# Weighing V every second step in a double burst, with three probability buffers and V in 17 columns per head

**Profiler page.** One profiled execution on the slowest core, in us unless ns is written; L12 is line 12 of the kernel. 1 busy time (PEld: TensorE's weight loads), 2 busy tenths in 40 slices (PEclk: granted clock), 3 DMA queues, 4 the chain that ended last, 5 costly groups with the idle time before them and its releaser, 6 DMA issues.

```text
span 1504.3 us, 24761 instructions
## 1 busy us (share of the span) xinstructions
PE 1315.6 (87%) x8744; PEld 647.2 (43%) x8744; DVE 1117.8 (74%) x3284; ACT 772.9 (51%) x1106; POOL 332.1 (22%) x291
## 2 busy tenths in 40 slices
PE   2579989898998999989998999989998999989965
PEld 2224334444553445444544445544454445534434
DVE  5588767878778787778777787778878687768513
ACT  1216656465545565546564565445654565555630
POOL 5300330116001350015301260013501062010103
PEclk9769989999999999999999999999999999999987
DMA  2770286506762175604864086511865057520141
GB/s 86 135 147 30 62 151 120 111 11 128 152 143 59 44 156 118 137 29 90 149 144 101 1 148 167 112 55 55 148 144 107 29 110 145 114 87 11 36 117 38
DMA packets 99468, 147.73 MB, mean 98 GB/s; under 512 B 17608, under 2 KB 53896, under 8 KB 99344
## 3 DMA queue, kind: packets, MB, share of 16 engines
q1 hardware_dynamic: 99344, 146.15, 45.5%
HBM read 102.31 MB, written 34.62 MB: 91 GB/s over the span
## 4 chain that ended last, share of the span: by engine, by line
PE 62%; DVE 26%; issue 5%; DMA 3%; POOL 1%; SPq 1%; ACT 1%; DVEq 0%; ACTq 0%; POOLq 0%
PE sm L996 15%; PE u L1029 13%; PE st L1013 11%; DVE sm L735 8%; DVE mx L739 5%; DVE xn L721 4%; PE sc L963 3%; PE sc L978 3%; PE sc L983 3%; PE sc L942 2%; PE st L1011 2%; PE sc L935 2%; DVE mx L735 2%; PE sc L939 2%; PE sc L946 2%
## 5 line engine op out<-in xcount | busy, mean ns | idle before, releaser
L633 ACT ACTIVATE prob<-st 128x1024 f32<-128x1024 f32 (+3 forms) x768 | 590.4, 813 | 431.6 <-PE st L1013 428.1
L735 DVE CUSTOM_DVE_ANT_0 sm<-sm,mask_qk 128x128 f32<-128x128 f32 (+3 forms) x1024 | 484.0, 511 | 145.1 <-PE sm L996 138.9
L996 PE MATMUL sm<-ks,qs 96*128 96x512 bf16 (+3 forms) x1536 | 457.7, 339 | 118.4 <-DVE mx L735 78.3
L1013 PE MATMUL st<-qs,ks 99*128 99x512 bf16 (+3 forms) x1536 | 414.9, 332 | 0.6 <-ACT prob L633 0.5
L739 DVE TENSOR_REDUCE mx<-sm 128x1 f32<-128x512 f32 x512 | 336.2, 686 | 55.0 <-PE sm L996 53.3
L1029 PE MATMUL u<-prob,vs 128*32 128x512 f32 (+3 forms) x3072 | 329.2, 502 | 3.0 <-ACT us L621 2.7
L996 PEld LDWEIGHTS sm<-ks,qs 96*128 96x128 bf16 x1536 | 138.4, 98 | 411.3 <-DVE mx L735 220.5
L1011 PE MATMUL st<-mask_kq,ident_b 128*128 128x128 bf16 x1024 | 209.3, 224 | 7.7 <-DMA qs<-mrow 7.7
L1013 PEld LDWEIGHTS st<-qs,ks 99*128 99x128 bf16 x1536 | 151.4, 100 | 119.7 <-issue 21.5
L524 POOL TENSOR_TENSOR rstd<-var,half 128x8 f32<-128x8 f32 x16 | 26.3, 1643 | 656.2 <-DVE var L715 656.2
L735 DVE DVE_READ_ACCUMULATOR2_ANT mx<- 128x1 f32 x1024 | 142.6, 139 | 0.0
(11 more groups left out here) (124 smaller groups left out, 1038.7 us busy)
## 6 DMA issues: line engine op xcount, KB each, us to landing
parts_scratch<-parts SPq DMA_DIRECT2D x32, 768.0 KB, 7.4
qs<-parts_scratch SPq DMA_DIRECT2D x192, 128.0 KB, 4.7
ks<-parts_scratch SPq DMA_DIRECT2D x192, 128.0 KB, 7.4
w<-L_ffn_W_dram SPq DMA_DIRECT2D x16, 1024.0 KB, 5.3
xa<-L_attn_x_dram SPq DMA_DIRECT2D x8, 1024.0 KB, 5.7
uc<-us SPq DMA_DIRECT2D x128, 64.0 KB, 2.4
w<-L_attn_x_dram SPq DMA_DIRECT2D x8, 1024.0 KB, 5.7
w<-inv_scratch SPq DMA_DIRECT2D x16, 512.0 KB
```

Source lines behind the costliest of these rows:

```text
L633: nc.scalar.activation(prob[:, n % 2, 2 * pair:2 * pair + 2, q0:NQ], st[:, pair, :, q0:NQ], ACT.Exp, scale=SCALE).then_inc(s["exped"], 1)
L735: last = nc.vector.tensor_tensor_reduce(out=scores, in0=scores, in1=mask_qk[:, NQ - w:NQ], scale=1.0, scalar=LOWEST, op0=ALU.add, op1=ALU. ...
L996: last = mm(sm[:, n % 2, j * w:(j + 1) * w], qs[0:ROWS, h, qb * P:(qb + 1) * P], ks[0:ROWS, h, k0:k0 + w], start=True, stop=True)
L1013: last = mm(st[:, pair, j, q0:NQ], ks[:, h, kb * P:(kb + 1) * P], qs[:, h, qh * NQ + q0:(qh + 1) * NQ], start=not diagonal, stop=True, ski ...
```

**Starting point.**

- time, median of 3 runs (lowest to highest): 1510.31 us (1508.25 to 1513.42)
- the profiled execution: its time, its span: 1506.01 us, 1504.3 us
- TensorE (PE) busy: 1315.6 us, 87%
- its weight loads (PEld): 647.2 us, 43%
- VectorE (DVE) busy: 1117.8 us, 74%
- ScalarE (ACT) busy: 772.9 us, 51%
- GpSimd (POOL) busy: 332.1 us, 22%
- mean granted TensorE clock: 0.957

**Task.**

```python
h = _layernorm(x, axis=-1) * (1 + ca) + sa
c_q = h @ W_dq;  Q = (c_q @ W_uq).reshape(Bx, Sx, N_HEADS, D_K)
c_kv = h @ W_dkv
K = (c_kv @ W_uk).reshape(Bx, Sx, N_HEADS, D_K)
V = (c_kv @ W_uv).reshape(Bx, Sx, N_HEADS, D_K)
scores = jnp.einsum('bqhd,bkhd->bhqk', Q, K) / math.sqrt(D_K)
scores = jnp.where(causal, scores, -jnp.inf)
attn = jax.nn.softmax(scores, axis=-1)
out = jnp.einsum('bhqk,bkhd->bqhd', attn, V).reshape(Bx, Sx, N_HEADS * D_K)
x = x + ga * (out @ W_o)
h = _layernorm(x, axis=-1) * (1 + cb) + sb
h1 = jnp.einsum('gmh,goh->gmo', xg, W1) + b1[:, None, :]   # xg: h in 8 groups
h2 = jnp.einsum('gmo,gho->gmh', h1, W2) + b2[:, None, :]
x = x + gb * h2
```

**Change tried.** TensorE weighs V only in even slots, and then for the two steps before, one right behind the other (16 matmul instructions where there were 8); the last two steps of the whole run follow the loop. `prob` has three buffers in place of two, and the waits on its use count three. V has 17 columns per head (16 and the ones) in place of 32, so that the other 15 rows of each head in `u` are no longer written, and VectorE zeroes `u` once. The estimate in `columns` counts the double burst in even slots and nothing in odd ones, with a higher cap, which moves maximum tiles among slots. `u_out` of a batch entry's last step moves into the first slot of the next.

```diff
@@ -52,6 +52,8 @@
     QH = S // NQ
     ROWS = 6 * DK
     VC = 32
+    VD = DK + 1
+    NB = 3
     SCALE = DK ** -0.5
 
 
@@ -151,7 +153,10 @@
         qh, kb = steps[slot % NST]
         diagonal = kb // QB == qh
         width = NQ - (max(kb - qh * QB, 0) * P)
-        attention = GH * (width + diagonal * P) + 4 * width
+
+        burst = 0 if slot % 2 else sum(4 * (NQ - max(k - q * QB, 0) * P) for q, k in
+                                       (steps[(slot - 2) % NST], steps[(slot - 1) % NST]))
+        attention = GH * (width + diagonal * P) + burst
         task = {"down": 4 * KD * NQ, "up": 4 * NQ, "v": 4 * 2 * D, "w12": 4 * KO * D, "attn_out": 4 * 2 * KD * D,
                 "ffn": 4 * 2 * KD * D}
         tensor = attention + sum(task.get(entry[0], NQ) for _, entry in slot_tasks[slot % NSL])
@@ -159,7 +164,7 @@
         task = {"max_t": 1300, "w12": 400, "bias": 800, "attn_out": 1300, "ffn": 600}
         vector = sum(task.get(entry[0], 0) for _, entry in slot_tasks[slot % NSL])
         vector += sum(cost for cost, slots in VECTOR_SLOTS if slot % NSL in slots)
-        return max(min(tensor, 8000) - vector, 500)
+        return max(min(tensor, 10000) - vector, 500)
 
     def maxima_of(slot):
         g0 = (slot + LEAD) // NST
@@ -228,12 +233,12 @@
         parts = sb("parts", [P, 2, 3, S], BF16)
         qs = sb("qs", [ROWS + 3, H, S], BF16)
         ks = sb("ks", [ROWS + 3, H, S], BF16)
-        vs = sb("vs", [P, T, H, VC])
+        vs = sb("vs", [P, T, H, VD])
         mx = sb("mx", [P, 2, GH, T])
         mx2 = sb("mx2", [P, 2, GH, T - QB])
         mrow = sb("mrow", [GH * T, 2, 3, P], BF16)
         mrow_r = sb("mrow_r", [GH * T, P])
-        prob = sb("prob", [P, 2, GH, NQ])
+        prob = sb("prob", [P, NB, GH, NQ])
         us = sb("us", [P, 2, S])
         uc = sb("uc", [P, KD, S])
         sums = sb("sums", [P, P])
@@ -387,7 +392,7 @@
                 sp.wait_ge(s["parts_stored"], a * 64 + (t + 1) * 32 + 32)
 
                 if not isinstance(a, int) or a > 0:
-                    sp.wait_ge(s["probs_used"], a * NSL - (NSL - (g + 1) * NST) + 2)
+                    sp.wait_ge(s["probs_used"], a * NSL - (NSL - (g + 1) * NST) + NB)
                 for w in range(2):
                     for block, part in enumerate((Q_PART, K_PART)[w]):
                         sp.dma_start((qs, ks)[w][block * DK:(block + 1) * DK, g * GH:(g + 1) * GH, :],
@@ -514,9 +519,7 @@
                                     pattern=[[-1, P]], channel_multiplier=1).then_inc(s["pool_const"], 1)
             nc.gpsimd.affine_select(out=mask_kq[:], in_=zeros, compare_op=ALU.is_ge, fill=MASKED, base=0,
                                     pattern=[[1, P]], channel_multiplier=-1).then_inc(s["pool_const"], 1)
-            nc.gpsimd.memset(vs[:, :, :, DK:VC], 0.0).then_inc(s["zeroed"], 1)
-            pool.wait_ge(s["zeroed"], 3)
-            nc.gpsimd.memset(vs[:, :, :, DK:DK + 1], 1.0).then_inc(s["pool_const"], 1)
+            nc.gpsimd.memset(vs[:, :, :, DK:VD], 1.0).then_inc(s["pool_const"], 1)
 
             def rstd_of(n, batch):
 
@@ -551,6 +554,7 @@
                 if post:
                     add_bias(b - 1)
 
+            pool.wait_ge(s["pool_const"], 7)
             rstd_of(0, 0)
 
             pool.wait_ge(ln_rstd[0], 1)
@@ -617,7 +621,7 @@
 
                     act.wait_ge(us_stored[g % 2], b * H * 8 + g // 2 * GH * 16 + 16)
                     act.wait_ge(sums_stored[g % 2], b * H * 8 + g // 2 * GH * 16 + 16)
-                act.wait_ge(s["probs_used"], b * NSL + last + 1 + 2)
+                act.wait_ge(s["probs_used"], b * NSL + last + 1 + NB)
                 nc.scalar.activation(us[:, g % 2, qh * NQ:(qh + 1) * NQ], u[:], ACT.Identity).then_inc(s["u_taken"], 1)
 
             def iteration(b, phase, pre, post):
@@ -630,7 +634,7 @@
                     act.wait_ge(s["probs_used"], step + 1)
                     for pair in range(2):
                         act.wait_ge(s["scores"], step * 2 + pair + 1)
-                        nc.scalar.activation(prob[:, n % 2, 2 * pair:2 * pair + 2, q0:NQ],
+                        nc.scalar.activation(prob[:, step % NB, 2 * pair:2 * pair + 2, q0:NQ],
                                              st[:, pair, :, q0:NQ], ACT.Exp, scale=SCALE).then_inc(s["exped"], 1)
                     for kind, task in slot_tasks[slot]:
                         if kind == "att" or (kind == "pre" and pre) or (kind == "post" and post):
@@ -638,13 +642,13 @@
 
                     if n > 0 and steps[n - 1][0] != qh:
                         u_out(b, g, steps[n - 1][0])
-                    elif n == 0 and g > 0:
-                        u_out(b, g - 1, QH - 1)
-                u_out(b, G - 1, QH - 1)
+                    elif n == 0 and b * G + g > 0:
+                        u_out(*divmod(b * G + g - 1, G), QH - 1)
 
             for task in PROLOGUE:
                 task_out(prologue, task, 0)
             each_batch(iteration)
+            u_out(B - 1, G - 1, QH - 1)
             for task in EPILOGUE:
                 task_out(epilogue, task, B - 1)
 
@@ -656,6 +660,7 @@
             nc.vector.memset(wuq[DC:2 * DC, :], 0.0).then_inc(s["dve_const"], 1)
             nc.vector.memset(wuk[0:DC, :], 0.0).then_inc(s["dve_const"], 1)
             nc.vector.memset(wuv[0:DC, :], 0.0).then_inc(s["dve_const"], 1)
+            nc.vector.memset(u[:], 0.0).then_inc(s["dve_const"], 1)
 
             dve.wait_ge(s["c_exped"], 1)
             nc.vector.tensor_scalar(c_exp[:], c_exp[:], 1.0, None, ALU.add).then_inc(s["silu_step"], 1)
@@ -884,7 +889,7 @@
         @block.tensor
         def _(pe):
             mm = nc.tensor.matmul
-            pe.sem_inc(s["probs_used"], 2)
+            pe.sem_inc(s["probs_used"], NB)
 
 
             pe.wait_ge(s["silued"], 1)
@@ -910,7 +915,7 @@
             pe.wait_ge(s["pool_const"], 7)
 
             pe.wait_ge(s["mods_done"], 1)
-            pe.wait_ge(s["dve_const"], 3)
+            pe.wait_ge(s["dve_const"], 4)
             pe.wait_ge(s["loaded_w"], 16 * 9)
 
             def task_in(phase, task, batch):
@@ -1015,8 +1020,9 @@
                               skip_group_check=True)
                 last.then_inc(s["scores"], 1)
 
-            def weigh(b, slot):
-
+            def weigh(step):
+
+                b, slot = divmod(step, NSL)
                 g, n = divmod(slot, NST)
                 qh, kb = steps[n]
                 q0 = max(kb * P - qh * NQ, 0)
@@ -1026,7 +1032,7 @@
 
                     pe.wait_ge(s["u_taken"], b * G * QH + g * QH + qh + 1)
                 for j in range(GH):
-                    last = mm(u[j * VC:(j + 1) * VC, q0:NQ], vs[:, kb, g * GH + j, :], prob[:, n % 2, j, q0:NQ],
+                    last = mm(u[j * VC:j * VC + VD, q0:NQ], vs[:, kb, g * GH + j, :], prob[:, step % NB, j, q0:NQ],
                               start=(kb == 0), stop=(kb == (qh + 1) * QB - 1), skip_group_check=True)
                 last.then_inc(s["probs_used"], 1)
 
@@ -1043,8 +1049,10 @@
                     score_tile(b, slot, 1)
                     for m in maxima[1:2]:
                         max_tile(b, *m)
-                    if slot > 0:
-                        weigh(b, slot - 1)
+                    if slot % 2 == 0 and b * NSL + slot > 0:
+
+                        weigh(b * NSL + slot - 2)
+                        weigh(b * NSL + slot - 1)
                     for m in maxima[2:before_tasks(maxima)]:
                         max_tile(b, *m)
                     for kind, task in slot_tasks[slot]:
@@ -1054,7 +1062,6 @@
                             task_in(phase, task, batch)
                     for m in maxima[before_tasks(maxima):]:
                         max_tile(b, *m)
-                weigh(b, NSL - 1)
 
             for task in PROLOGUE:
                 if task == UPS[1][0]:
@@ -1072,6 +1079,8 @@
                 max_tile(0, *m)
             pe.wait_ge(s["k_ones"], 1)
             each_batch(iteration)
+            weigh(B * NSL - 2)
+            weigh(B * NSL - 1)
             for task in EPILOGUE:
                 task_in(epilogue, task, B - 1)
```

**After the run.** Change in run time: +3.1%.

| | before | after |
|---|---|---|
| time, median (lowest to highest) | 1509.28 us (1506.66 to 1513.42) | 1557.55 us (1553.61 to 1559.35) |
| ratio after / before, 95% interval | | 1.0314 (1.0281 to 1.0346) |
| span of the profiled execution | 1504.3 us | 1557.6 us |
| PE busy / DVE busy / ACT busy | 1315.6 / 1117.8 / 772.9 us | 1321.6 / 1119.5 / 774.1 us |
| granted TensorE clock | 0.957 | 0.959 |

A forecast was written before the change was run, and what follows sets the result against it. TensorE was taken to set the pace in the loop (62% of the chain of waits, VectorE 26%). From 1510 us, 28 us of a 46 us saving came off and 5 us for VectorE went on: 1487 us, range 1458 to 1518 us.

The forecast's parts named there:

- The saving at changes of width: TensorE, entering and leaving bursts between full-width matmuls and narrow ones into `u`: 0.24 us each, 192 fewer bursts, 46 us saved.
- ScalarE has room: Given with room in weight loads as the reason to count nothing for 17 columns or the third buffer: 0 us.
- The 5 us for VectorE: Added time: VectorE idles some 0.5 us in a double-burst slot and TensorE waits for it later; 5 us.
- The discount: Only about 62% of TensorE's 46 us, where TensorE is the chain, was to reach the end: 28 us.
- The way named as the strongest against it: VectorE's idling in double-burst slots binds: 192 x 0.5 us, two thirds (64 us) return as TensorE waits; 1528 us; slower overall 0.21.
- Counting nothing for 17 columns and the third buffer: 17 columns in place of 32 and a third buffer change no time, since weight loads and ScalarE have room: 0 us.

**Why the prediction was wrong.**

The forecast was 1487 us, 23 us faster, with a range to 1518 us; the kernel took 1557.55 us, 48 us slower.

The main cause: the burst of V in each slot was TensorE work behind which VectorE reduced maxima and ScalarE took exponentials. Gathering two bursts in every even slot left the odd slots without that cover. TensorE then waits for VectorE, whose maxima have two buffers, and for ScalarE, whose scores have room for one step. With the third buffer, the 17 columns and the moved copy of `u`, but one burst per slot and the maximum tiles placed by the old estimate, the kernel took 1498.84 us; with nothing but the double burst put on top, 1560.23 us (at a lower granted clock, 0.948 against 0.959, which by an estimate from the spans is worth at most 20 us of the 61). With this old placing most of the loss hangs on VectorE: with its maxima cut to 32 keys, the same two kernels took 1424.24 us with single and 1423.65 us with double bursts, so that, the clocks allowed for, at least 41 us of loss became at most 7 us. In the changed kernel itself, which places the tiles by a new estimate, the trace has 39 us more of TensorE's waits ahead of maximum tiles and 49 us more ahead of scores; no run took VectorE or ScalarE away there.

Point by point:

- **The saving at changes of width came as forecast.** I counted 0.24 us per burst and 46 us for 192 bursts. In the trace before, the median loss around a burst is 0.24 us; in the changed kernel a double burst loses 0.23 us. That is 91 us for the 376 places before and 45 us for the 192 after, a saving of 46 us. The whole lost time around bursts fell by 78 us (141.5 to 63.2 us), but the other 32 us were mostly waits of maximum tiles that used to end right behind a burst, and these came back elsewhere. The Trainium skill, "TensorEngine Tiling (Array Packing)", section "Key Properties", says that changing the tiling mode drains TensorE; the 0.23 us agree with it.
- **"ScalarE has room" failed.** It is busy 50% of the span, but that is a mean over slots that are no longer alike. `st` holds the scores of one step, so TensorE cannot make the scores of the next before the first exponentials are done. An odd slot without a burst and with one maximum tile has 1.07 us of streaming for TensorE, while its two exponentials take 1.94 us. TensorE's lost time ahead of scores, mostly waits for ScalarE, rose from 28.6 to 77.9 us: 49 us for which the sum had no term.
- **The 5 us for VectorE failed by a factor of eight.** TensorE's lost time ahead of maximum tiles rose from 92.7 to 160.2 us, 67 us; 28 us of that is made up for by the shorter waits right behind bursts. The 39 us that are left lie almost all in odd slots (35 us).
- **The discount was of the wrong kind.** I took 62% of the saving, the chain's share of TensorE. But the question was not what share of a shorter time shows at the end: the work was moved from one slot to its neighbour, and new waits came that no share of the saving can stand for. In the six batch entries between the first and the last, the even slots grew by 1.01 us and the odd ones shrank by 0.77 us.
- **The way named as the strongest against it had the right sign and the wrong place.** It was that VectorE, with two tiles in hand, runs dry during a burst of 1.9 us, and gave 1528 us: 64 us of TensorE's waits against the 46 us saved. This set the whole saving against the waits, where the forecast counted 28 us of it; with 28 us it comes to 1546 us. In the trace 35 of the 39 us for VectorE lie in the odd slots, not behind the burst, and the 49 us for ScalarE were in neither number, so that its nearness to 1557.55 us is in part luck. With the maximum tiles placed by the old estimate, and a third tile put between the halves of the double burst, the kernel got slower, 1588.45 us against 1560.23 us: VectorE's wait left the even slots (61.4 to 40.1 us) and came back in the odd ones (109.8 to 124.8 us), while the time around bursts rose by 34 us. Most of the loss for VectorE lies in the slots that lost their burst.
- **The new estimate, to which I gave no term, does not mend it.** It sends more maxima to the even slots (104 against 48 of a batch entry, 83 against 69 before). Compared with the old estimate under double bursts, TensorE loses 11 us less ahead of maxima (171.2 to 160.2 us) and 30 us more ahead of scores (47.5 to 77.9 us), as the emptier odd slots run into the exponentials. Around the bursts it loses 14 us less, but the kernel with the old estimate ran at a lower granted clock (0.947 against 0.959 in the two traces), and the bursts in its stretches at 1.2 GHz make up that difference. The times are 1557.55 and 1560.23 us. With one burst per slot the new estimate costs 34 us by itself (1532.55 against 1498.84 us).
- **Counting nothing for 17 columns and the third buffer was about right.** With these and the moved copy of `u` alone the ratio was 0.9925 (0.9895 to 0.9955). Which of the three gives the 0.7% was not tried.

What stays open: with VectorE's maxima cut, the double burst still gained nothing, where 63 us less were lost around bursts. The sums put 32 us of that on maxima in odd slots, which the cut did not make free, and 23 us on waits ahead of scores; no run made either engine free of cost, so this split is read from the trace and not shown by a run. Neither is the split of the changed kernel's own loss into 39 us ahead of maxima and 49 us ahead of scores, nor what the other 13 us, ahead of tasks, wait for. And no run with the new estimate had cheap maxima, or more room for scores, so which engine sets that kernel's 48 us is not shown.

**What to carry to other kernels.**

Where several engines keep pace through one or two buffers, the work of the busiest engine is also cover for the others: before gathering it into longer bursts, ask slot by slot what stands between two uses of the same buffer afterwards, and compare TensorE's own work in the shortest slot with the other engines' time for one slot (here 1.07 us of streaming against 1.94 us of exponentials). Here a saving of 0.23 us per burst was real, 46 us in all, and was still lost because the gathering left every second slot without cover. The mean busy shares (50% of ScalarE, 72% of VectorE) did not show this.

**What the runs showed of the hardware.**

Going from full-width matmuls into a burst of V, four matmuls side by side, and back costs TensorE 0.23 us beyond the streaming (median; 0.24 us with 32 columns per head), 0.09 us ahead of the burst and 0.14 us behind it. A second set of eight instructions of the same width adds no more than its streaming: 16 instructions of 512 columns hold TensorE 1.84 us, where 2 x 0.853 us = 1.71 us are streaming. Weight loads of V took 95 ns (mean) in 17 columns with single bursts, 98 ns with the change, and 108 ns in 32 columns before.
